# Marking a token's picks by replacing found values on VectorE, and bucket codes as products of group marks

**Trace summary.** One profiled execution on the slowest core, in us unless ns is written; L12 is line 12 of the kernel. 1 busy time (PEld: TensorE's weight loads), 2 busy tenths in 40 slices (PEclk: granted clock), 3 DMA queues, 4 the chain that ended last, 5 costly groups with the idle time before them and its releaser, 6 DMA issues.

```text
span 1674.3 us, 43720 instructions
## 1 busy us (share of the span) xinstructions
PE 1463.9 (87%) x11021; PEld 1230.9 (74%) x11022; DVE 1090.5 (65%) x5097; ACT 978.0 (58%) x3360; POOL 1124.0 (67%) x2635
## 2 busy tenths in 40 slices
PE   6999899898898989888988985079999999999998
PEld 5787677677677767767767774068888888888887
DVE  4777677677666667767767764346666666666665
ACT  4997687677777777777777774023333333333333
POOL 3667877877787877787787786745555555555554
PEclk9999999899889988999999997579999999999999
DMA  8310010010010101001001001111111111111110
GB/s 197 90 42 20 22 36 19 20 36 19 19 29 27 19 20 37 19 20 37 19 20 37 15 19 25 13 31 38 33 28 33 32 36 34 30 33 36 37 34 8
DMA packets 76330, 55.22 MB, mean 33 GB/s; under 512 B 32735, under 2 KB 69954, under 8 KB 76224
## 3 DMA queue, kind: packets, MB, share of 16 engines
q1 hardware_dynamic: 65120, 35.75, 8.5%
q0 software_dynamic: 11104, 18.44, 4.0%
HBM read 37.00 MB, written 19.03 MB: 33 GB/s over the span
## 4 chain that ended last, share of the span: by engine, by line
PE 36%; POOL 31%; issue 21%; DVE 4%; ACT 4%; POOLq 2%; DMA 1%; DVEq 0%; SPq 0%
PE bank L809 10%; PE bank L435 7%; PE bank L437 6%; PE bank L436 6%; POOL vn L1205 5%; PE bank L797 5%; ACT s_sb L1570 2%; POOL token_ids L650 2%; DVE s_sb L1689 2%; POOL first L587 2%; POOL spare L408 1%; POOL in_order L586 1%; POOL above L583 1%; POOL rstd L459 1%; POOL hmul L463 1%
## 5 line engine op out<-in xcount | busy, mean ns | idle before, releaser
L1570 ACT ACTIVATE s_sb<-s_sb,smin 128x256 f32<-128x256 f32 (+1 forms) x1024 | 454.3, 454 | 158.5 <-DVE smin L1689 157.3
L1689 DVE CUSTOM_DVE_ANT_0 s_sb<-bank,causal 128x256 f32<-128x256 f32 (+1 forms) x1024 | 295.4, 353 | 54.5 <-issue 44.5
L1415 PE MATMUL bank<-s_sb,vn 128*64 128x256 f32 (+1 forms) x2048 | 221.4, 360 | 41.1 <-POOL vn L1205 41.1
L1205 POOL TENSOR_TENSOR vn<-v_sb,rz 128x256 f32<-128x256 f32 x256 | 157.7, 616 | 134.8 <-DVE rz L1680 130.7
L865 ACT ACTIVATE act_sb<-bank 128x512 f32<-128x512 f32 x138 | 82.7, 599 | 256.9 <-PE bank L437 256.9
L408 POOL TENSOR_TENSOR spare<-ones 128x1 f32<-128x1 f32 x420 | 100.8, 240 | 196.1 <-DVE y_sb L939 183.4
L1400 PE MATMUL bank<-qk_sb 64*128 64x256 f32 (+1 forms) x2048 | 220.5, 358 | 2.8 <-DVE v_sb L1671 2.2
L1415 PEld LDWEIGHTS bank<-s_sb,vn 128*64 128x64 f32 x2048 | 138.0, 148 | 108.6 <-POOL vn L1205 37.8
L1400 PEld LDWEIGHTS bank<-qk_sb 64*128 64x128 f32 x2048 | 180.5, 203 | 43.9 <-issue 26.2
L435 PE MATMUL bank<-wgu_hi,hT_hi 128*128 (+1 forms) x483 | 183.6, 380 | 25.2 <-issue 22.2
L1570 ACT ACTIVATION_READ_ACCUMULATOR s_sb<-s_sb,smin 128x1 f32 x1024 | 203.0, 198 | 0.0
(11 more groups left out here) (244 smaller groups left out, 3627.5 us busy)
## 6 DMA issues: line engine op xcount, KB each, us to landing
mod_bc<-mod_table SPq DMA_DIRECT2D x32, 192.0 KB, 3.0
mod_bc<-mod_rows SPq DMA_DIRECT2D x32, 128.0 KB
token_rows<-hrow SPq DMA_DIRECT2D x32, 128.0 KB
token_rows<-x_all SPq DMA_DIRECT2D x32, 128.0 KB
token_rows<-mod_bc SPq DMA_DIRECT2D x32, 128.0 KB
stage<-in_L_attn_W_qkv_dram SPq DMA_DIRECT2D x1, 1536.0 KB, 8.3
token_rows<-cw SPq DMA_DIRECT2D x32, 48.0 KB
ids_sb<-token_ids,place_sb POOLq DMA_INDIRECT x72, 2.7
```

The costliest lines, as they stand in the source:

```text
L1205: pool.tensor_tensor(vn[:, j % 4].rearrange("p k (h d) -> p k h d", d=DH), v_sb[:, :, j * P:(j + 1) * P].rearrange("p k (h d) -> p k h d", ...
L1415: ins = pe.matmul(pZ[h * DH:(h + 1) * DH, p * S + k * P:p * S + S], vn[:, j % 4, k, h * DH:(h + 1) * DH], src[:, 0:S] if k == 0 else src[: ...
L1570: ins = act.activation(s_sb[:, n, cols], s_sb[:, n, cols], ACT.Exp, bias=smin[:, n, k:k + 1], scale=-1.0, accum_out=zsum[:, j % 4, k, h:h ...
L1689: ins = dve.tensor_tensor_reduce(s_sb[:, n, cols], pS[j % 2 * 2 + h][:, cols], causal[:, cols], 1.0, 3e38, ALU.add, ALU.min, smin[:, n, k: ...
```

**Timings so far.**

| | before |
|---|---|
| time, median of 3 runs | 1669.12 us |
| the profiled execution, its own time | 1676.07 us |
| its span | 1674.3 us |
| TensorE matmul busy | 1463.9 us (87%) |
| VectorE busy | 1090.5 us (65%) |
| ScalarE busy | 978.0 us (58%) |
| GpSimd busy | 1124.0 us (67%) |
| chain that ended last, PE | 36% |
| chain that ended last, POOL | 31% |
| chain that ended last, issue | 21% |
| mean granted TensorE clock | 0.935 |

**Reference program.**

```python
scores = jax.nn.sigmoid(x @ gate_weight.T)                  # 32 experts
sc = scores + gate_bias
grp = sc.reshape(T, 4, 8)
group_scores = jax.lax.top_k(grp, 2)[0].sum(-1)
_, gidx = jax.lax.top_k(group_scores, 2)                    # 2 of 4 groups
gmask = jax.nn.one_hot(gidx, 4).sum(1)
masked = jnp.where(jnp.repeat(gmask, 8, axis=1) > 0, sc, -jnp.inf)
_, topidx = jax.lax.top_k(masked, 6)                        # 6 experts
tw = jnp.take_along_axis(scores, topidx, axis=-1)
tw = tw / (tw.sum(-1, keepdims=True) + 1e-20) * 0.2
cw = (jax.nn.one_hot(topidx, 32) * tw[..., None]).sum(1)    # weights of the experts
acw = jax.nn.one_hot(topidx[:, 0] // 2, 16)                 # the first pick's anchor
```

**Modification.** GpSimd's `pick` (13 steps: comparisons with the sixth value and the sixth index) is gone, and so are VectorE's `max_index` calls. GpSimd copies the first of the top values, and the first six, into two lists that are otherwise filled with 3e38 (`wants`); VectorE replaces the found values in copies of the masked scores (`match_replace`, two lists for two tiles of tokens) and turns them into the picked weights with one operation. The masked scores have eight more elements that hold 3e38. A bucket's mark is the product of the marks of its two groups, and the running counts alternate between two buffers. `weigh` makes the first pick's mark, and stands in the second quad of the next sequence. Behind the loop `weigh` and `scatter_ids` change places with `group_scores` between them.

```diff
-        masked = sb("masked", [P, KT, E])
+        masked = sb("masked", [P, KT, E + 8])
+        want = sb("want", [P, 2, KT, 8])
+        left = sb("left", [P, 2, KT, E + 8])
...
-        CODE_STEPS = 9
-        PICK_STEPS = 13
+        CODE_STEPS = 6
+        PICK_STEPS = 2
...
         def sigmoids(dve, s):
             dve.wait_ge(den_done, s + 1)
             if not below(s, 1):
-                dve.wait_ge(pick_step, s * PICK_STEPS)
+                dve.wait_ge(sum_step, s * SUM_STEPS)
             dve.reciprocal(sg[:], den[:]).then_inc(sg_done, 1)
...
-            pool.tensor_tensor(masked_g, grouped, penalty[:].rearrange("p k (g a) -> p (k g) a", a=1)
-                               .broadcast_to([P, KT * N_GROUP, G8]), ALU.add).then_inc(mask_step, 1)
-
-        def group_codes(pool, s):
+            pool.tensor_tensor(masked[:, :, 0:E].rearrange("p k (g e) -> p k g e", e=G8),
+                               sel[:].rearrange("p k (g e) -> p k g e", e=G8),
+                               penalty[:].rearrange("p k (g a) -> p k g a", a=1).broadcast_to(in_groups),
+                               ALU.add).then_inc(mask_step, 1)
+
+        def group_codes(pool, s, par):
             base = s * CODE_STEPS
             pool.tensor_scalar(gsel[:], rank[:], 1.5, None, ALU.is_lt).then_inc(code_step, 1)
-            pool.tensor_copy(before[:, 0], before[:, KT]).then_inc(code_step, 1)
             pool.wait_ge(code_step, base + 1)
-            pool.tensor_tensor(gcode[:], gsel[:], gweight[:].rearrange("p (a g) -> p a g", a=1)
-                               .broadcast_to([P, KT, N_GROUP]), ALU.mult).then_inc(code_step, 1)
-            pool.wait_ge(code_step, base + 3)
-            pool.tensor_tensor(gsel[:, :, 0:2], gcode[:, :, 0:2], gcode[:, :, 2:4], ALU.add).then_inc(code_step, 1)
+            at = 0
+            for n in range(1, N_GROUP):
+                pool.tensor_tensor(onehot[:, :, at:at + n], gsel[:, :, 0:n], gsel[:, :, n:n + 1].broadcast_to([P, KT, n]),
+                                   ALU.mult).then_inc(code_step, 1)
+                at += n
             pool.wait_ge(code_step, base + 4)
-            pool.tensor_tensor(gcode[:, :, 0:1], gsel[:, :, 0:1], gsel[:, :, 1:2], ALU.add).then_inc(code_step, 1)
-            alone(pool, code_step, base + 5, 5)
-            for k in range(KT):
-                pool.tensor_scalar(onehot[:, k], codes[:], gcode[:, k, 0:1], None, ALU.is_equal).then_inc(code_step, 1)
-            for k in range(KT):
-                pool.wait_ge(code_step, base + 6 + 2 * k)
-                pool.tensor_tensor(before[:, k + 1], before[:, k], onehot[:, k], ALU.add).then_inc(code_step, 1)
+            pool.tensor_tensor(before[:, par, 1], before[:, par, 0], onehot[:, 0], ALU.add).then_inc(code_step, 1)
+            pool.wait_ge(code_step, base + 5)
+            pool.tensor_tensor(before[:, 1 - par, 0], before[:, par, 1], onehot[:, 1], ALU.add).then_inc(code_step, 1)
 
         def largest(dve, s):
             wait_apart(dve, mask_step, s * MASK_STEPS + MASK_STEPS, 10)
             for k in range(KT):
-                ins = dve.max(top8[:, k, :], masked[:, k, :])
-            ins.then_inc(top_step, 1)
-            wait_apart(dve, top_step, s * 2 + 1, 6)
-            for k in range(KT):
-                ins = dve.max_index(idx8[:, k, :], top8[:, k, :], masked[:, k, :])
-            ins.then_inc(top_step, 1)
-
-        def pick(pool, s):
-            base = s * PICK_STEPS
-            alone(pool, top_step, s * 2 + 2, 6)
-            pool.tensor_copy(idxf[:], idx8[:]).then_inc(pick_step, 1)
-            last = TOP_K - 1
-            for k in range(KT):
-                pool.tensor_scalar(at_least[:, k], masked[:, k], top8[:, k, last:last + 1], None, ALU.is_ge).then_inc(pick_step, 1)
-                pool.tensor_scalar(above[:, k], masked[:, k], top8[:, k, last:last + 1], None, ALU.is_gt).then_inc(pick_step, 1)
-            alone(pool, pick_step, base + 1, 7)
-            for k in range(KT):
-                pool.tensor_scalar(in_order[:, k], iota_e[:], idxf[:, k, last:last + 1], None, ALU.is_le).then_inc(pick_step, 1)
-                pool.tensor_scalar(first[:, k], iota_e[:], idxf[:, k, 0:1], ANCHOR_ALPHA, ALU.is_equal, ALU.mult).then_inc(pick_step, 1)
-            pool.wait_ge(pick_step, base + 5)
-            pool.tensor_tensor(at_least[:], at_least[:], above[:], ALU.subtract).then_inc(pick_step, 1)
-            pool.wait_ge(pick_step, base + 10)
-            pool.tensor_tensor(at_least[:], at_least[:], in_order[:], ALU.mult).then_inc(pick_step, 1)
-            pool.wait_ge(pick_step, base + 11)
-            pool.tensor_tensor(at_least[:], at_least[:], above[:], ALU.add).then_inc(pick_step, 1)
-            pool.wait_ge(pick_step, base + 12)
+                ins = dve.max(top8[:, k, :], masked[:, k, 0:E])
+            ins.then_inc(top_done, 1)
+
+        def wants(pool, s):
+            alone(pool, top_done, s + 1, 6)
+            pool.tensor_copy(want[:, 0, :, 0:1], top8[:, :, 0:1])
+            pool.tensor_copy(want[:, 1, :, 0:TOP_K], top8[:, :, 0:TOP_K]).then_inc(want_done, 1)
+
+        def pick(dve, s):
+            wait_apart(dve, want_done, s + 1, 6)
+            for r in range(2):
+                for k in range(KT):
+                    ins = dve.match_replace(left[:, r, k], want[:, r, k], masked[:, k], -3e38)
+            ins.then_inc(pick_step, 1)
+            dve.wait_ge(pick_step, s * PICK_STEPS + 1)
             if not below(s, 1):
-                pool.wait_ge(sum_step, s * SUM_STEPS - 2)
-            pool.tensor_tensor(wpick[:], at_least[:], sg[:], ALU.mult).then_inc(pick_step, 1)
+                dve.wait_ge(weight_step, s * WEIGHT_STEPS)
+            dve.scalar_tensor_tensor(out=wpick[:], in0=left[:, 1, :, 0:E], scalar=-2e38, in1=sg[:], op0=ALU.is_le,
+                                     op1=ALU.mult).then_inc(pick_step, 1)
...
         def weigh(pool, s, par):
             base = s * WEIGHT_STEPS
-            pool.wait_ge(sum_step, s * SUM_STEPS + SUM_STEPS)
+            alone(pool, sum_step, s * SUM_STEPS + SUM_STEPS, 7)
+            pool.tensor_scalar(first[:], left[:, 0, :, 0:E], -2e38, ANCHOR_ALPHA, ALU.is_le, ALU.mult).then_inc(first_done, 1)
             if not below(s, 2):
                 pool.wait_ge(weights_out[par], s * 8 - 8 * par)
             pool.tensor_tensor(wscale[:], wsum[:, 2], fifth[:], ALU.mult).then_inc(weight_step, 1)
+            pool.wait_ge(first_done, s + 1)
             pool.tensor_tensor(cw[:, par, :, E:RW], first[:, :, 0:E:2], first[:, :, 1:E:2], ALU.add).then_inc(weight_step, 1)
...
+            pool.memset(masked[:, :, E:E + 8], 3e38)
+            pool.memset(want[:], 3e38).then_inc(route_consts, 1)
...
-                        group_codes(pool, b - 3)
+                        group_codes(pool, b - 3, 1 - par)
                     if u == 3 and not below(b, 2):
                         one_more(pool, b - 2)
                     if u == 3 and not below(b, 3):
-                        pick(pool, b - 3)
+                        wants(pool, b - 3)
                     scale_v(g, 2 * u, b * 4 + (2 if u < QUADS // 2 else 4))
...
                         scatter_ids(pool, b - 3, 1 - par)
-                        weigh(pool, b - 3, 1 - par)
+                    if u == 1 and not below(b, 4):
+                        weigh(pool, b - 4, par)
...
             selection(pool, NB - 2)
-            scatter_ids(pool, NB - 3, 1)
             weigh(pool, NB - 3, 1)
             group_scores(pool, NB - 2)
+            scatter_ids(pool, NB - 3, 1)
             mask_groups(pool, NB - 2)
-            group_codes(pool, NB - 2)
+            group_codes(pool, NB - 2, 0)
             one_more(pool, NB - 1)
-            pick(pool, NB - 2)
+            wants(pool, NB - 2)
...
                         if not below(b, 3):
+                            pick(dve, b - 3)
                             sums_of_picks(dve, b - 3)
                         if not below(b, 2):
```

More of the change, by code:

```diff
@@ L74, in adaln_block_kernel @@
         earlier = sb("earlier", [P, N_GROUP, N_GROUP])
-        iota_e = sb("iota_e", [P, E])
         unused = sb("unused", [P, 12])
@@ L135, in adaln_block_kernel @@
         top8 = sb("top8", [P, KT, 8])
[L136 to L140, removed]
         first = sb("first", [P, KT, E])
@@ L146, in adaln_block_kernel @@
         gsel = sb("gsel", [P, KT, N_GROUP])
-        gcode = sb("gcode", [P, KT, N_GROUP])
-        gweight = sb("gweight", [P, N_GROUP])
-        codes = sb("codes", [P, BUCKETS])
         onehot = sb("onehot", [P, KT, BUCKETS], F16)
-        before = sb("before", [P, KT + 1, BUCKETS], F16)
+        before = sb("before", [P, 2, KT, BUCKETS], F16)
         ahead = sb("ahead", [P, KT, BUCKETS])
@@ L285, in adaln_block_kernel @@
         code_step = sem("code_step")
-        top_step = sem("top_step")
+        top_done = sem("top_done")
+        want_done = sem("want_done")
+        first_done = sem("first_done")
         pick_step = sem("pick_step")
```

(49 more changed lines are left out.)

**Outcome.** The kernel now needs 4.5% less time.

The changed kernel takes 1595.05 us (1594.04 to 1595.84, four runs) against 1670.85 us before; the ratio is 0.9551 with a 95% interval of 0.9516 to 0.9585. The two profiled spans, 1674.3 and 1593.1 us, lie 81.2 us apart; the medians lie 75.8 us apart, because the kernel before varies by 11 us from run to run.

What follows compares the result with a forecast made beforehand. TensorE paces attention, waiting mid-pair for GpSimd's scaled values and at the loop's end for VectorE's masked scores. Gains of 42 us over 14 pairs and 10 us behind attention gave 1618 us, range 1592 to 1652.

Steps and rivals of the forecast that it cites:

- The middle of a pair: Mid-pair in the attention loop: picks leave GpSimd's queue, so TensorE's 2.5 us wait for scaled values ends, shorter waits too.
- TensorE's wait for the scaling: Middle of each pair: TensorE's wait for GpSimd's scaled values should end, 2.5 us off a pair.
- its waits for the bucket counts: Attention loop: TensorE's short waits for bucket counts should end as well, 0.8 us off a pair.
- small ones: Attention loop: small waits behind late GpSimd work should go, 0.6 us off a pair.
- The clock: Attention loop: TensorE's clock dips less after stalls, perhaps 0.5 us off a pair.
- GpSimd's codes: GpSimd's bucket codes in the attention part: they lose about 1.3 us of operations.
- The loop's end: End of each pair: VectorE's replacements and one added operation delay the next masks, adding some 1.4 us a pair.
- In the middle of a pair this fits into the 4.28 us.: Mid-pair: VectorE's added replacements and operation fit into its 4.28 us wait for GpSimd's last scaling.
- The count of sequences: Whole attention part: priced as 14 pairs at 3.0 us gained each, 42 us in all.
- Behind attention: After attention: three blocks of picks and codes in one chain shrink some 3 us each; with reordered scatters, 10 us gained.

**Why the kernel became faster, and by more than forecast.**

**The main cause** is what stood in GpSimd's queue ahead of the last scaling of a sequence's values. Before, 5.2 us of comparisons for the picks stood there, and the weighing; VectorE waited up to 4.3 us for that scaling, and TensorE 2.5 us. The loop's body holds two sequences; a middle sequence is the interval from the first to the second of them, without the loop's jump. In it the stretch from the scaling ahead of the picks to the last one went from 14.12 to 10.89 us, and the interval from 30.99 to 27.62. With 4.8 us of additions whose results go nowhere in the picks' place, and the weighing put back, the changed kernel took 1670.44 us, as long as the kernel before (ratio 1.0006, interval 0.9986 to 1.0026). In its trace that kernel keeps 13.9 us of gain behind attention and is 8 us slower than the kernel before up to there, since the weighing, which now makes the first pick's mark too, takes 1.4 us in place of 0.6: its middle sequences take 31.4 us at full clock, against 30.8. The additions alone brought the changed kernel from 1595.05 to 1633.22 us, the weighing alone to 1602.78. The same additions in two places with idle time took 1595.97 us, so it is the place and not GpSimd's amount of work. The Trainium skill (Perfetto Trace Analysis, "Optimization Strategies") says to work on the engine that blocks the critical path when the matmul engine stands idle. The trace agrees: GpSimd was busy for only 67% of the span, and with work of its queue gone from ahead of that scaling, TensorE's waits for it went, 26.7 us between 300 and 1000 us.

**The measured time against the forecast.** The forecast was a gain of 52 us, the two traces lie 81 us apart, and the medians 76 us; 1595 us lies 3 us inside the lower end of the range given. The parts below say where the 29 us come from: 21 from the loop's end, 11 from the sequences at which the loop doesn't jump, 3 from behind attention and 1.5 from ahead of the first sequence, less 7 in the middle sequences.

**The middle of a pair.** The forecast took off 2.5 us for TensorE's wait for the scaling, 0.8 for its waits for the bucket counts and 0.6 for small ones, and 0.5 for the clock: 4.4 us. Measured were 3.8 us (31.42 to 27.63, mean of 12), of which 3.2 are there at full clock too (30.8 to 27.6). The mechanism held. GpSimd's codes lost 1.0 us of operations (2.4 to 1.4), not 1.3. One term was no gain of its own: with only the new bucket codes in the kernel before, the wait for the counts vanished, but the kernel took 1674.05 against 1675.04 us, since TensorE then waited for the scaling instead.

**The clock.** It was forecast at 0.5 us a pair, and that is about its size in the middle: five of the 13 middle sequences before stood at a granted clock of 0.89 and took some 1.3 us longer than the other eight, which is 0.5 us in the mean; after, all 13 stand at 1.00. Of the boundary sequences, those that hold the loop's jump, nine of twelve stood at 0.90 before and six after, the others at 0.95 with 1.2 us less: 0.3 us more. In the middle the half clock came back in two ways: with the additions and the weighing put back, where TensorE waits 2.7 us for the scaling (three sequences at 0.90), and with eight more replacements in each sequence, where it waits 1.3 us for VectorE's masked scores (five at 0.94). With the additions alone the longest wait is 0.9 us, and no middle sequence stands below 1.00. Why it comes in some sequences and not in others with the same waits stays open. The Trainium skill (TensorE: Matmul & The Clock Gate, "What's actually happening") says that the array runs at half clock unless it has been busy of late; the trace agrees in so far as no middle sequence whose waits stay at 0.9 us or less falls below 1.00, in any of these kernels.

**The loop's end: the step that failed.** The forecast charged 1.4 us a pair there, for VectorE's replacements ahead of the next masks; the boundary sequence instead became 0.4 us shorter (32.53 to 32.15), and at like clock it didn't change (31.6 and 31.5 us at 0.95, 32.7 and 32.8 at 0.90). The term was mis-sized: VectorE reaches the next sequence only 0.09 us later. The work in its queue grew by only 0.45 us, because a replacement with its value load takes 0.17 us and not 0.27, the operation behind them 0.23 and not 0.4, and because VectorE's own wait of 0.48 us for GpSimd's picks went away; 0.37 us of that vanished in a shorter gap behind it (3.07 to 2.70 us). That work there is paid at all held: when eight more replacements, 1.36 us, were put in each sequence, the boundary grew by 1.07 us, of which 0.5 at like clock. A second term was missing. The weighing, now in the next sequence, costs at the boundary about what it gives in the middle: with it put back the boundary took 31.23 instead of 32.15 us. So it is not VectorE's queue alone that sets the boundary; what the weighing holds up there was not found.

**"In the middle of a pair this fits into the 4.28 us."** The forecast held VectorE's new work to be free there, as VectorE had waited 4.28 us. True for the change itself, but that room went with GpSimd's delay: the eight more replacements cost 1.0 us in the middle at full clock, 1.44 in the mean with the half clock that came back, and 35.7 us in all. After the change VectorE's queue and GpSimd's both set the pace.

**The count of sequences.** The forecast took 14 pairs at 3.0 us, 42 us. The loop makes 13 passes with 12 jumps; its 12 pairs of a middle and a boundary sequence gained 4.2 us each, 50 us. The seven other intervals, the middle of the last pass and six at the sequences unrolled ahead of and behind the loop, hold no jump and gained 17 us: the first two nothing, the other five 3.2 to 4.1 us each. Pricing these as half pairs with a boundary missed some 10 us; the boundary term missed some 20.

**Behind attention** the forecast was 10 us, and the span from the last residual addition to the end fell by 12.8 (637.1 to 624.3). There the three last sequences run in one chain of GpSimd and VectorE. With the new codes alone it was 4.6 us shorter in one trace. That the rest belongs to the picks and to the new order was read from the chain, and not tested apart.

**What to carry to other kernels.**

Find which instruction of a queue the slowest engine waits for last, and count only what stands ahead of it and doesn't fit into idle time: here 4.8 us of work cost 2.4 us a middle sequence in one place and nothing in two others. Price the loop's body and the sequences outside it apart, as a cost at the loop's jump exists only inside. When such a queue is relieved, ask what the next engine has left: before the change VectorE had 4.3 us to spare in the middle of a pair, afterwards 1.4 us more work there cost 1.0 us at full clock. And compare sequences at like granted clock before a difference is put down to work: at the loop's end the whole mean difference was one of clock and of one long sequence.

**What the runs showed of the hardware.**

A replacement of eight values in 128x40 f32 is recorded with 0.18 us, and its value load with 0.08, but they follow each other every 0.17 us in the kernel with more replacements: load and replacement overlap with their neighbours.

```profile
629.40 0.18 DVE L576 MATCH_REPLACE8 again<-want,masked 128x40 f32<-128x40 f32 x1
629.50 0.08 DVE L576 MATCH_VALUE_LOAD again<-want,masked 128x8 f32 x1
629.57 0.18 DVE L576 MATCH_REPLACE8 again<-want,masked 128x40 f32<-128x40 f32 x1
```

The Trainium skill (Vector Engine (DVE) Microarchitecture Reference, 3.9) calls the value load the prerequisite of the replacement; the trace agrees, as each replacement has its own.
